# A fused attention and feed-forward kernel: the output projection two cells behind its transposes, score bursts and peak transposes in other cells

## What was changed

"wo" goes from cell 8 to cell 9, with a score burst in cell 8 between "turn" (cell 7) and "wo", so that the projection is two cells and two bursts behind the transposes. Since another burst stands between the two, the usual wait of a burst already covers the copy of the transposes, and the extra wait is kept only where no burst is between (the last body). The other score bursts go from cells 10 to 13 and 17 to 20 to cells 11, 13, 14, 15, 17, 18 and 19, "peak" from 22 to 21, the "st" bursts from 24 to 27 to cells 23, 24, 25 and 27. The instructions stay the same.

```diff
@@ plan_of
-    if not first:
-        plan[7].append(("turn", 0))
-        plan[8].append(("wo", 0))
     if not last:
         plan[4].append(("k", 0))
         plan[5].append(("q", 0))
         plan[6].append(("v", 0))
+    if not first:
+        plan[7].append(("turn", 0))
+        plan[9].append(("wo", 0))
+    if not last:
         for n in range(PAIRS * BPQ):
-            plan[(10, 11, 12, 13, 17, 18, 19, 20)[n]].append(("nat", (n // BPQ, n % BPQ)))
-        plan[22].append(("peak", 0))
+            plan[(8, 11, 13, 14, 15, 17, 18, 19)[n]].append(("nat", (n // BPQ, n % BPQ)))
+        plan[21].append(("peak", 0))
         for b in range(BPQ):
-            plan[24 + b].append(("st", (0, b)))
+            plan[(23, 24, 25, 27)[b]].append(("st", (0, b)))
@@ burst, kind "wo"
-                        pe.wait_ge(work_used, n)
+                        if last:
+                            pe.wait_ge(work_used, n)
@@ behind the loop, TensorE
-                    burst(kind, 0, n0 + u, 2 * (u % 2), BODIES, False, False)
+                    burst(kind, 0, n0 + u, 2 * (u % 2), BODIES, False, True)
@@ behind the loop, VectorE
-                    evacuate(kind, 0, n0 + u, 2 * (u % 2), BODIES, False, False)
+                    evacuate(kind, 0, n0 + u, 2 * (u % 2), BODIES, False, True)
```

## The computation

```python
Q, K, V = proj(Wq, bq), proj(Wk, bk), proj(Wv, bv)     # per head
cos_pm = jnp.cos(phase_modulators)                     # 16 channels x 16 heads
for each channel w:
    m = cos_pm[w][None, :, None, None]
    scores = einsum('bhqd,bhkd->bhqk', Q * m, K * m) * SCALE
    scores = scores * cos(KERR * scores * scores)
    acc += (softmax(scores) @ V) * iw[w]
combined = acc / 16
out = einsum('bse,ef->bsf', combined, Wo) + bo
```

## The kernel as it stood

| | before |
|---|---|
| median of 3 runs | 4132.83 us (4131.75 to 4133.59) |
| profiled execution | 4131.24 us, its span 4129.3 us |
| ScalarE (ACT) busy | 3677.3 us, 89% |
| VectorE (DVE) busy | 3288.4 us, 80% |
| TensorE (PE) busy | 3151.2 us, 76% |
| GpSimd (POOL) busy | 1381.6 us, 33% |
| ScalarE's exponentials, line 838 | 1920, 3474.6 us busy, 263.3 us idle before them, 228.5 of it ended by `pv` (line 921) |
| mean granted TensorE clock | 0.968 of full speed |

### One profiled run, no edit

One profiled execution on the slowest core, in us unless ns is written; L12 is line 12 of the kernel. 1 busy time (PEld: TensorE's weight loads), 2 busy tenths in 40 slices (PEclk: granted clock), 3 DMA queues, 4 the chain that ended last, 5 costly groups with the idle time before them and its releaser, 6 DMA issues. The chain is left out here.

```text
span 4129.3 us, 64931 instructions
## 1 busy us (share of the span) xinstructions
PE 3151.2 (76%) x23502; PEld 1165.0 (28%) x23502; DVE 3288.4 (80%) x2998; ACT 3677.3 (89%) x2304; POOL 1381.6 (33%) x913
## 2 busy tenths in 40 slices
PE   6777777777777777777777777777777777777658
PEld 3432222222222222222222222222222222222124
DVE  4768888888888888888888888888888888888736
ACT  5569999999999999999999999999999999999955
POOL 2413333333333333333333333333333233333332
PEclk9889999999999999999999999999999999999979
DMA  2000000000000000000000000000000000000001
GB/s 58 1 1 1 1 0 0 0 0 0 0 0 0 0 0 0 0 0 0 0 0 0 0 0 0 0 0 0 0 0 0 0 0 0 0 0 0 1 1 41
DMA packets 17052, 10.68 MB, mean 3 GB/s; under 512 B 240, under 2 KB 16624, under 8 KB 17008
## 3 DMA queue, kind: packets, MB, share of 16 engines
q1 hardware_dynamic: 17008, 10.11, 0.9%
HBM read 5.91 MB, written 4.19 MB: 2 GB/s over the span
## 5 line engine op out<-in xcount | busy, mean ns | idle before, releaser
L838 ACT ACTIVATE ex<-st 128x2048 f32<-128x2048 f32 x1920 | 3474.6, 1896 | 263.3 <-PE att_psum L921 228.5
L921 PE MATMUL att_psum<-ex,v_now 128*32 128x512 f32 x16384 | 2013.7, 612 | 778.4 <-ACT ex L838 738.2
L921 PEld LDWEIGHTS att_psum<-ex,v_now 128*32 128x32 f32 x16384 | 444.8, 111 | 1991.0 <-issue 1202.9
L761 POOL TENSOR_TENSOR gain<-sums,iw 128x128 f32<-128x128 f32 x128 | 57.2, 447 | 2231.2 <-DVE sums L1056 2231.2
L771 POOL TENSOR_TENSOR turned<-turned 128x544 f32<-128x544 f32 (+1 forms) x256 | 756.4, 2955 | 20.1
L1051 DVE STREAM_TRANSPOSE turned<-att_psum 128x512 f32<-128x512 f32 x512 | 363.5, 710 | 212.8 <-POOL att L784 116.7
L974 DVE TENSOR_REDUCE peak<-att_psum 128x4 f32<-128x1024 f32 x256 | 307.9, 1203 | 217.7 <-PE att_psum L874 217.5
L986 DVE COPY st<-att_psum 128x1024 f32<-128x1024 f32 x256 | 308.0, 1203 | 169.8 <-PE att_psum L889 169.8
L1029 DVE SCALAR_TENSOR_TENSOR ex<-frac 128x2048 f32<-128x2048 f32 x128 | 382.4, 2988 | 7.3 <-PE att_psum L921 7.2
L1033 DVE SCALAR_TENSOR_TENSOR frac<-frac 128x2048 f32<-128x2048 f32 x128 | 385.0, 3008 | 0.1
L1037 DVE SCALAR_TENSOR_TENSOR bits<-frac,bits 128x2048 f32<-128x2048 f32 x128 | 325.9, 2546 | 1.1
(11 more groups left out here) (152 smaller groups left out, 1972.4 us busy)
## 6 DMA issues: line engine op xcount, KB each, us to landing
x<-in_x_dram SPq DMA_DIRECT2D x8, 512.0 KB, 7.5
out_dram<-x SPq DMA_DIRECT2D x4, 1024.0 KB, 5.1
groups<-in_groups_dram SPq DMA_DIRECT2D x1, 652.0 KB, 7.0
params<-in_params_dram SPq DMA_DIRECT2D x1, 632.0 KB, 6.6
early<-in_early_dram SPq DMA_DIRECT2D x1, 392.0 KB, 3.4
```

The costliest lines, as they stand in the source:

```text
L838: nc.scalar.activation(ex[:, 2 * jj + k].rearrange("p b k q -> p (b k q)"), st[:, h, jj].rearrange("p b q -> p (b q)"), ACT.Exp, scale=sca ...
L921: ins = nc.tensor.matmul(psum[STRIP * b:STRIP * (b + 1), PV + (c // HPP) % 4, :], v_now[:, b, kc, h * HPP + jj, :], ex[:, 2 * jj:odd + 1:o ...
```

## Forecast, written ahead of the run

ScalarE was taken to bound the stage; 31 bodies times 4.6 us of long hole are 143 us, 133 us with 0.3 us left in each, so 4132.8 becomes about 4000 us, between 3985 and 4040.

## On the chip

Run time went down by 2.6%.

The changed kernel took 4026.61 us (median of 4 runs, 4025.27 to 4028.73) against 4133.21 us before (now four runs as well, 4131.75 to 4134.72): ratio 0.9743, 95% interval 0.9726 to 0.9759. 106.6 us are gone; the forecast was 133 us.

The account below looks back on a forecast made before the run.

Parts of the forecast that it names:

- ScalarE bounds the stage: Where the change acts, ScalarE's exponentials run unbroken at 1.81 us each, 108.4 us for a body's 60; P·V ends the holes.
- The long hole of 4.6 us: ScalarE's wait at the output projection, 4.6 us in each of 31 bodies; claimed to close or leave some tenths.
- The score bursts are spread, so VectorE should keep up: VectorE, with scores and peaks spread, has 96 us of work in a body, 86% of 111.3 us, and should keep up.
- The body of the prediction's rows: Profiled body: copy done at 2014.31, projection from 2015.57 taking 3.78 us at clock 0.61, ScalarE starting again at 2023.17.
- The 0.3 us of hole left in a body: Remainder of ScalarE's long hole allowed in each of 31 bodies, making the saving 133 us instead of 143 us.
- The strongest way to the other side: VectorE, without its catch-up pause, finishes offloaded exponentials late; new holes of 4.6 us or more, about 4140 us; slower: 0.03.

## Review

### Why the prediction was right in kind and 27 us too hopeful

The main cause: output projection and transposes stood in neighbouring cells, so TensorE, and behind it ScalarE, waited in each body for VectorE's copy of the transposed result. (A body is the attention of four batches and four heads in 32 cells; 31 bodies have the projection of the body before in them. ScalarE, which computes the exponentials, may be two cells ahead of P·V, the product of the exponentials with V on TensorE.) One more cell between the two takes this wait off the path. With only that move the kernel took 4031.26 us, against 4132 us before in the same session and 4026.61 us with the whole change. What is left over, about 1.1 us in each body, begins with VectorE: it computes one exponential of cell 15 in seven passes, and the last one now comes late. With one reduction taken from in front of it the kernel took 3999.44 us.

- **ScalarE bounds the stage: right.** Its idle time before the exponentials, ended by P·V, fell from 228.5 to 122.9 us, and the time by 106.6 us. ScalarE's idle times between exponentials, its holes, account for every version: 4132 us plus 31 times the difference of the holes per body from 7.4 us comes within 8 us of the measured median (holes read from 1000 to 3000 us of each trace):

| version | holes per body | sum gives | measured median |
|---|---|---|---|
| before | 7.4 us | | 4132 us |
| projection one cell later, nothing else | 3.9 us | 4024 us | 4031 us |
| the other moves, nothing else | 9.0 us | 4181 us | 4182 us |
| whole change | 3.9 us | 4025 us | 4027 us |
| whole change, score burst 13 to 12 | 3.0 us | 3996 us | 3999 us |
| whole change, score burst 11 to 10 | 5.8 us | 4082 us | 4083 us |
| before, TensorE's pause at the projection filled with idle transposes | 6.8 us | 4113 us | 4112 us |
| the other moves, and the pause filled | 7.0 us | 4119 us | 4120 us |

- **The long hole of 4.6 us goes: right, and wholly.** The long hole stood before ScalarE's cell 10, behind the projection. 0.3 us were to be left of it; none is, ScalarE runs through cell 10. The prediction laid the hole to the copy and the fallen clock together, and both have a part. With the projection still in its old cell and idle transposes in TensorE's pause ahead of it, the five bodies in which the clock stayed at 1.00 behind the projection have a hole of 2.87 us; so about 2.9 us are the copy. Most other holes are 3.9 to 4.6 us: the rest, up to 1.7 us, is the low clock, at which two P·V groups took 5.28 us instead of 3.64 us. The body of the prediction's rows, with a hole of 6.10 us, is one of 5 in 29 in which the projection itself was slow too (3.78 us instead of 2.05 us in the bodies of 4.5 us). The mean of 4.6 us, which the sum used, already held this mixture.
- **The score bursts are spread, so VectorE should keep up: the step that failed.** The moves of bursts bring nothing by themselves: with them alone the kernel took 4182.13 us, 50 us more than before. And VectorE doesn't quite keep up. Its share in the middle rose from 83% to 87% (1657.77 and 1749.78 of 2000 us), near the forecast 86%, but a share doesn't say when a particular result is ready. (Its work in a body, forecast at 96 us, became 98.4 us through the moved bursts, which put two passes beside GpSimd's fold; with the projection alone moved it stayed at 96.2 us, and VectorE was late all the same.) VectorE in the body of the kernel before with a hole of 6.10 us (L995 adds the projection to x, L974 reduces a score burst, L1056 is the reciprocals, L1041 the last pass):

```profile
2019.57 1.22 DVE L995 TENSOR_TENSOR x<-x,att_psum 128x1024 f32 x1 [2.86 <-PE att_psum L901]
...
2025.51 1.23 DVE L974 TENSOR_REDUCE peak<-att_psum 128x4 f32<-128x1024 f32 x1 [1.84 <-PE att_psum L874]
...
2029.59 0.95 DVE L1056 RECIPROCAL sums<-turned 128x128 f32<-128x128 f32 x1
...
2041.74 2.27 DVE L1041 SCALAR_TENSOR_TENSOR ex<-ex,bits 128x2048 f32<-128x2048 f32 x1
```

It sat idle for 2.86 and 1.84 us in the hole and right behind it, and caught up the remaining 1.4 us. Its reciprocals for the first fold began 16.2 us after ScalarE's cell 9, of which 6.1 were the hole: 10.1 us of ScalarE's working time (10.1 us as well in a body with a hole of 4.51 us). In the changed kernel they begin 11.6 us after it (2087.68 and 2076.10). From there the chain is nearly fixed (the fold, in which GpSimd scales and adds up the results of eight channels, the transpose that waits for it, a reduction, the last pass, P·V of cell 15), and the last pass begins 12.1 us behind the reciprocals in either kernel. So the pass begins 0.55 us instead of 2.1 us ahead of ScalarE's cell 16, and ScalarE waits 0.44 to 0.47 us before cell 17 in 21 of 29 bodies, and 2.3 to 2.5 us in the other 8, in which the clock falls right there (granted 0.57 to 0.71).
- **The term that was mis-sized.** The 0.3 us of hole left in a body were put at the projection and should have been 1.1 us before cell 17: 7.4 less 3.9 is 3.45 us, not 4.3, times 31 is 107 us, not 133.
- **The strongest way to the other side was the right mechanism at a quarter of its size.** It said that VectorE, without the pause in which it caught up, would finish late and open new holes of 4.6 us or more. VectorE does finish late, but by 1.5 us; ScalarE's lead takes 1.0 us of that at full clock, and with the low clock on top the new hole is 1.1 us on average.

That the chain is the cause of what is left is shown by moving one burst at a time. With a reduction taken from behind the transpose and put in front of it (score burst from cell 13 to 12), the fold hides it: the pass behind it takes 2.32 us instead of 3.35 us, and the transpose begins no later. The hole before cell 17 is gone in all 29 bodies, those of the low clock among them, and 27 us with it. How the 27 us divide between the late pass and the low clock is an estimate from the holes: 31 times 0.46 us, 14 us, are there at full clock, and the rest came with the clock. With a reduction put in front of the reciprocals (11 to 10) the reciprocals begin 1.0 us later, that hole grows from 0.47 us (at full clock) to 1.38 us, and the kernel takes 56 us more. Over 29 bodies of either trace the hole went only from 1.0 to 1.4 us on average, since the changed kernel has 8 long ones; most of the 56 us are two other holes, of 1.63 and 1.34 us in 13 of the 29 bodies, behind stretches with the clock at 0.56 and 0.58.

What stays open is why the clock falls in one place and not in another. Filling TensorE's pause in the kernel before with idle transposes brought 19 us instead of the 47 expected, and in most bodies the clock fell right behind the projection all the same; with the other moves in, the same filling brought 62 us. Open, too, is whether the new places of the score bursts add anything once the projection is moved: 4026.61 and 4031.26 us have overlapping intervals.

### What to carry to other kernels

Where one engine produces, a second copies and the first consumes, count the copying engine's queue in front of the copy, and put so much other work between producer and consumer that the queue and the copy fit in; one cell (3.6 us of ScalarE's time) was enough here. When a hole on the bounding engine is closed, look for who used it to catch up, and follow that engine's next deadline, not its share of busy time. If it waits for a third engine on the way, put its loose work in front of that wait and not behind it.

### What the runs showed of the hardware

- The granted TensorE clock acts at its two levels, 1.2 and 2.4 GHz, within a body: a stretch of three microseconds behind the projection had 0.50 in the kernel before, and a P·V group took 1.92 us at 1.00, and 3.40 us in a stretch at 0.59 of the version with the score burst in cell 10. The Trainium skill, "TensorE: Matmul & The Clock Gate", section "What's actually happening", says that the gate follows how busy TensorE has been recently. The traces agree in part: filling the pause brought bodies at 1.00 throughout (hole 2.87 us), and in another body of the same kernel it didn't keep the clock from falling to 0.50.
- Moving bursts that are off the critical path moved the clock's falls and cost 50 us, 1.3%; filling TensorE's pause took 42 of them back. In this kernel the order of light work on a partly busy TensorE isn't free.
- VectorE's two-input passes take longer beside GpSimd's fold: in the changed kernel the same pass (L1035) took 2.29 us at 2064.96 us and 3.73 us at 2089.63 us, where it begins beside the fold's scaling (2089.20 to 2091.22 us). The next pass (L1039) took 3.35 us when it began beside the fold's first addition and 2.32 us when a reduction stood before it. The Trainium skill, "GPSIMD Engine Reference", section "Specifications", says that GpSimd shares its SBUF interfaces with VectorE and that instructions with two SBUF inputs contend. The trace agrees for the fold's scaling and first addition; the pass of 2.29 us ran beside the second, smaller addition (2065.18 us, 2.72 us) and shows no slowing, and GpSimd's two additions took 3.3 and 2.7 us each time.
